# Causal attention by head pairs in two token halves, with the mask preset in PSUM

### What does this kernel compute?

```python
xn = (x - mean) / sqrt(var + 1e-5)
Q, K, V = (einsum('bmd,hdk->bhmk', xn, P) for P in (P_q, P_k, P_v))   # per head 512 x 64
logits  = Q @ K.T / sqrt(64), -inf above the diagonal
weights = softmax(logits)
x = x + einsum('bhmv,hdv->bmd', weights @ V, P_o)
```

### What was edited?

The unit of work becomes a pair of heads with one half of the tokens (256): 16 units, the first 8 with the first half. Query, key and value are made per unit, with a bank each; keys and values of all pairs are kept. The scores of the two heads of a tile are issued next to each other, with `qT` and `kT` in different row halves, into a bank per tile and head. There the mask stands already: ScalarE copies it from SBUF, and the scores accumulate onto it (`start=False`); at the start 16 matmuls open the four banks. The weighing by the reciprocal sums goes from VectorE to GpSimd, the copies of query, key, value and mixed output from ScalarE to VectorE, and all copies of transposed blocks to ScalarE. All engines' orders are new, with the units in a pipeline of nine steps.

```diff
-            def score(m):
-                ...
-                for k, rows in enumerate(BANK_ROWS):
-                    ...
-                    for i in rows:
-                        c0, keys = ROW[i][1], (i + 1) * P
-                        pe.matmul(sc[k][:, c0:c0 + keys], qT[half, p % 2, i * P:(i + 1) * P], kT[half, p % 2, 0:keys],
-                                  start=True, stop=False, skip_group_check=True)
-                        mm = pe.matmul(sc[k][:, c0 + i * P:c0 + keys], shared.identb[:], diag[:],
-                                       start=False, stop=True, skip_group_check=True)
-                    mm.then_inc(scored, 1)
+            def score(u, i):
+                ...
+                keys = (t + 1) * P
+                for h in range(2):
+                    mm = pe.matmul(SCORE[i][h][:, 0:keys], qT[rows(h), u % 2, i * P:(i + 1) * P], kT[rows(h), pair_of(u), 0:keys],
+                                    start=False, stop=True, skip_group_check=True)
+                mm.then_inc(scored[i], 1)
...
+                pe.matmul(QUERY[:, 0:TWO], w_q[:, pair_of(u), :], xn[:, tokens_of(u)], start=True, stop=True).then_inc(q_done, 1)
...
+                for j in range(keys + 1):
                     for h in range(2):
+                        v = val[:, pair_of(u), j, rows(h)]
+                        if j < keys:
+                            mm = pe.matmul(MIX[rows(h), 0:TWO], v, pT[:, u % 2, h, j:j + keys + 1:keys, :],
+                                            start=(j == 0), stop=False, skip_group_check=True)
+                        else:
+                            mm = pe.matmul(MIX[rows(h), P:TWO], v, pT[:, u % 2, h, 2 * keys, :],
+                                            start=False, stop=True, skip_group_check=True)
...
+            for bank in SCORE[1] + SCORE[0]:
+                for k in range(TILES):
+                    mm = pe.matmul(bank[:, k * P:(k + 1) * P], shared.identb[:], shared.identb[:], start=(k == 0), stop=True,
+                                   skip_group_check=True)
+                mm.then_inc(opened, 1)
...
+            for n in range(-8, UNITS):
+                turn(n + 3, 1, 0)
+                turn(n + 3, 0, 0)
+                query(n + 6)
+                key(n + 8)
+                score(n + 5, 0)
+                value(n + 7)
+                project_out(n)
+                mix(n + 2)
+                turn(n + 4, 0, 1)
+                turn(n + 4, 1, 1)
+                score(n + 6, 1)
...
+            def preset(u, i, h):
+                ...
+                    if u >= 1:
+                        act.wait_ge(exped[1][h], u)
+                keys = (t + 1) * P
+                act.copy(SCORE[i][h][:, 0:keys], mask[:, T - keys:T]).then_inc(masked[i][h], 1)
...
+            for n in range(-8, UNITS):
+                turned_out(n + 3, 1, 1)
+                preset(n + 5, 0, 0)
+                preset(n + 5, 0, 1)
+                turned_out(n + 3, 1, 0)
+                turned_out(n + 3, 0, 0)
+                exponentials(n + 5, 1, 1)
+                exponentials(n + 5, 1, 0)
+                preset(n + 6, 1, 1)
+                preset(n + 6, 1, 0)
+                exponentials(n + 5, 0, 0)
+                exponentials(n + 5, 0, 1)
+                turned_out(n + 4, 0, 1)
...
+            for n in range(-8, UNITS):
+                attention_out(n + 1)
+                maxima(n + 5, 1, 1)
+                maxima(n + 5, 1, 0)
+                reciprocals(n + 4, 0)
+                biases(n + 5, 1)
+                query_out(n + 6)
+                key_out(n + 8)
+                maxima(n + 5, 0, 1)
+                maxima(n + 5, 0, 0)
+                add(n)
+                biases(n + 5, 0)
+                reciprocals(n + 5, 1)
+                value_out(n + 7)
...
+            def weigh(u, i, h):
+                ...
+                some = probs[i][:, u % 2, h, 0:keys]
+                pool.tensor_tensor(some, some, rtotal[:, u % 2, i, h:h + 1].to_broadcast([P, keys]), ALU.mult).then_inc(weighed[i][h], 1)
```

More of the change, by code:

```diff
@@ L669, in rwkv_ffn @@
     return mem
+UNITS = 2 * PAIRS
 def causal(nc, shared, ins, before):
@@ L701, in causal @@
-        BANK_COLS = [[0], [1, 3], [2]]
-        ROWS_BEFORE = [1, 3, 4]
-        s = mem.sem
-        cleared, warmed = s("cleared"), s("warmed")
-        const_in, diag_done = s("const_in"), s("diag_done")
-        xn_ready = s("xn_ready")
+        qT, kT = mem.sb("qT", [P, 2, TWO]), mem.sb("kT", [P, PAIRS, T])
+        val = mem.sb("val", [P, PAIRS, TILES, P])
+        probs = [mem.sb(f"probs{i}", [P, 2, 2, (3 + i) * P]) for i in range(2)]
+        pT = mem.sb("pT", [P, 2, 2, 7, P])
+        top, bias = mem.sb("top", [P, 2, 2, 2]), mem.sb("bias", [P, 2, 2, 2])
@@ new lines, in causal @@
+        total, rtotal = mem.sb("total", [P, 2, 2, 2]), mem.sb("rtotal", [P, 2, 2, 2])
+        oT = mem.sb("oT", [P, 2, TWO])
+        hat = mem.sb("hat", [P, TILES, P])
+        stats, moments = mem.sb("stats", [P, TILES, 6]), mem.sb("moments", [P, TILES, 2])
+        vareps, rstd = mem.sb("vareps", [P, TILES]), mem.sb("rstd", [P, TILES])
+        warm = mem.sb("warm", [P, 2])
+        ps = [mem.bank(f"b{k}") for k in range(8)]
+        QUERY, KEY, VALUE = ps[0], ps[3], ps[2]
+        SCORE = ((ps[6], ps[7]), (ps[4], ps[5]))
@@ new lines, in causal @@
+        TURN = ((ps[1], ps[1]), (ps[2], ps[3]))
+        MIX, OUT = ps[0], ps[3]
+        NORM = (ps[2], ps[1])
+        s = mem.sem
+        cleared, warmed, mask_in, opened = s("cleared"), s("warmed"), s("mask_in"), s("opened")
+        pair = lambda name: (s(name + "0"), s(name + "1"))
+        four = lambda name: (pair(name + "0_"), pair(name + "1_"))
+        turned, stated, aggregated, vareps_done = (s(n) for n in ("turned", "stated", "aggregated", "vareps_done"))
+        rstd_done, hat_done, back, xn_ready = (s(n) for n in ("rstd_done", "hat_done", "back", "xn_ready"))
@@ L708, in causal @@
         q_done, k_done, v_done = s("q_done"), s("k_done"), s("v_done")
         q_out, k_out, v_out = s("q_out"), s("k_out"), s("v_out")
[L710 to L717, removed]
-        w_q, w_k, w_v, w_o = (shared.w_heads[:, k, :, :] for k in range(4))
+        masked, topped, exped, weighed, p_turned, pT_out = (
+            four(n) for n in ("masked", "topped", "exped", "weighed", "p_turned", "pT_out"))
@@ L719, in causal @@
+        rows = lambda h: slice(DH * h, DH * h + DH)
+        turns_of = lambda u, i: u + 1 if i else u + 1 - PAIRS
         block = ctx.enter_context(nc.Block())
@@ L722, in _, with query @@
         def _(sp):
-            sp.dma_start(diag_in[:], ins["c_diag"]).then_inc(const_in, 16)
+            sp.dma_start(mask[:, T - P:T], ins["c_diag"]).then_inc(mask_in, 16)
         @block.tensor
         def _(pe):
-            def query(p):
-                if p >= PAIRS:
+            def query(u):
+                if not exists(u):
                     return
[L732 to L736, removed]
@@ L738, in key @@
-            def key(p):
-                if p >= PAIRS:
-                    return
[L741 to L745, removed]
-                    return
[L747 to L750, removed]
+                pe.wait_ge(xn_ready, half_of(u) + 1)
@@ new lines, in query, with key @@
+                if 1 <= u < 5:
+                    pe.wait_ge(q_out, u)
+                elif u >= 5:
+                    pe.wait_ge(oT_out, u - 4)
+                pe.matmul(QUERY[:, 0:TWO], w_q[:, pair_of(u), :], xn[:, tokens_of(u)], start=True, stop=True).then_inc(q_done, 1)
+            def key(u):
+                if not exists(u):
+                    return
+                pe.wait_ge(xn_ready, half_of(u) + 1)
+                if 1 <= u < 5:
+                    pe.wait_ge(k_out, u)
+                elif u >= 5:
+                    pe.wait_ge(pT_out[1][1], u - 4)
+                pe.matmul(KEY[:, 0:TWO], w_k[:, pair_of(u), :], xn[:, tokens_of(u)], start=True, stop=True).then_inc(k_done, 1)
@@ new lines, in value @@
+            def value(u):
+                if not exists(u):
+                    return
+                pe.wait_ge(xn_ready, half_of(u) + 1)
+                if u < 1:
+                    pe.wait_ge(xn_ready, 1)
+                elif u < 4:
+                    pe.wait_ge(v_out, u)
+                else:
+                    pe.wait_ge(pT_out[1][0], u - 3)
+                for i in range(2):
+                    t = tile_of(u, i)
+                    mm = pe.matmul(VALUE[:, i * P:(i + 1) * P], xn[:, t * P:(t + 1) * P], w_v[:, pair_of(u), :],
+                                    start=True, stop=True, skip_group_check=True)
@@ L771, in turn @@
[L771 to L781, removed]
@@ L783, in mix @@
-            def mix(p):
-                if p < 0:
-                    return
[L787 to L792, removed]
-                    for h in range(2):
-                        half = slice(DH * h, DH * h + DH)
```

(273 more changed lines are left out.)

98 lines of the change are left out of this document (14 added, 84 removed).

### What does the profiler show before the change?

One profiled execution on the slowest core, in us unless ns is written; L12 is line 12 of the kernel. 1 busy time (PEld: TensorE's weight loads), 2 busy tenths in 40 slices (PEclk: granted clock), 3 DMA queues, 4 the chain that ended last, 5 costly groups with the idle time before them and its releaser, 6 DMA issues. The chain is left out here.

```text
span 748.7 us, 21567 instructions; the slowest of 8 cores (734.9 to 748.7 us)
## 1 busy us (share of the span) xinstructions
PE 639.4 (85%) x8400; PEld 394.0 (53%) x8400; DVE 535.9 (72%) x1134; ACT 389.3 (52%) x814; POOL 407.2 (54%) x305
## 2 busy tenths in 40 slices
PE   1744776999999966699999999999999999999966
PEld 0421232455555532357566666656665667576754
DVE  3799742245655546578889888988878898889842
ACT  1511652225444423466666666666666666667651
POOL 1134100000000006998988988998889888988821
PEclk9975687569998997799999999999999999999997
DMA  8910000000000002213152324424242424222310
GB/s 210 327 41 0 1 0 4 0 1 1 1 1 1 0 3 99 64 48 86 38 163 60 116 70 132 116 59 131 72 116 59 144 58 117 58 67 60 85 32 7
DMA packets 24292, 49.54 MB, mean 66 GB/s; under 512 B 4800, under 2 KB 8640, under 8 KB 23296
## 3 DMA queue, kind: packets, MB, share of 16 engines
q1 hardware_dynamic: 23232, 47.11, 21.8%
q10 hardware_dynamic: 960, 1.06, 0.5%
HBM read 22.85 MB, written 0.26 MB: 31 GB/s over the span
## 5 line engine op out<-in xcount | busy, mean ns | idle before, releaser
L1782 POOL TENSOR_TENSOR lay_rn<-lay_n2c,all_minus_half 128x16 f32<-128x16 f32 x48 | 139.8, 2913 | 25.2 <-DVE lay_n2c L1589 23.8
L1791 POOL TENSOR_TENSOR lay_qka<-lay_qkc,lay_qks 128x512 f32<-128x512 f32 x96 | 121.3, 1275 | 16.4 <-DVE lay_qks L1573 16.4
L1146 PE MATMUL lay_b<-all_w_qkv,all_x 128*128 128x512 f32 x192 | 99.7, 634 | 6.3 <-DVE all_x L1704 2.9
L1802 POOL TENSOR_TENSOR all_w_heads<-lay_qka,lay_rn 128x512 f32<-128x512 f32 x96 | 98.8, 1051 | 0.0
L115 POOL TENSOR_TENSOR lay_ln_rstd<-lay_ln_vareps,all_minus_half 128x4 f32<-128x4 f32 x1 | 1.0, 1007 | 158.1 <-DVE lay_ln_vareps L109 158.1
L1573 DVE TENSOR_TENSOR lay_qkc<-lay_b,lay_cos 128x512 f32<-128x512 f32 x96 | 65.6, 684 | 9.9 <-POOL lay_sin L1772 4.1
L1413 ACT ACTIVATE lay_sq<-lay_b 128x512 f32<-128x512 f32 x96 | 57.7, 603 | 28.9 <-DVE lay_qks L1573 25.7
L1197 PE MATMUL lay_b<-all_ident,all_w_heads 128*128 128x128 f32 x384 | 54.2, 281 | 18.6 <-POOL all_w_heads L1802 18.6
L1583 DVE TENSOR_REDUCE lay_n<-lay_sq 128x16 f32<-128x1024 f32 x48 | 58.0, 1209 | 10.7 <-ACT lay_sq L1413 10.0
L1197 PEld LDWEIGHTS lay_b<-all_ident,all_w_heads 128*128 128x128 f32 x384 | 46.2, 144 | 37.1 <-POOL all_w_heads L1802 26.4
L1573 DVE TENSOR_TENSOR lay_qks<-lay_b,lay_sin 128x512 f32<-128x512 f32 x96 | 65.3, 680 | 0.0
(11 more groups left out here) (206 smaller groups left out, 1298.3 us busy)
## 6 DMA issues: line engine op xcount, KB each, us to landing
lay_val<-lay_v_tok SPq DMA_DIRECT2D x144, 128.0 KB, 2.4
all_w_qkv<-w_qkv SPq DMA_DIRECT2D x6, 1536.0 KB, 8.0
lay_val<-lay_v_tok SPq DMA_DIRECT2D x94, 64.0 KB, 2.0
all_w_o<-w_o SPq DMA_DIRECT2D x6, 512.0 KB, 5.1
all_w_heads<-w_heads SPq DMA_DIRECT2D x1, 2048.0 KB, 13.8
all_w<-w SPq DMA_DIRECT2D x6, 341.0 KB, 4.9
all_w<-w SPq DMA_DIRECT2D x6, 192.0 KB, 5.5
rwkv_w_kvr<-w_kvr SPq DMA_DIRECT2D x1, 768.0 KB, 14.4
```

The lines of the kernel that those rows point to most:

```text
L1146: pe.matmul(ps[PROJ[w][m % 2][j]][:], x0[:, at:at + P], w_qkv[:, l % 2, c0:c0 + BANK], start=True, stop=True).then_inc(proj[w][j], 1)
L1782: pool.tensor_tensor(rn[:, m % 2, w, :], n2c[:, m % 2, w, :], shared.minus_half[:, 0:HEADS], ALU.pow).then_inc(rnorm[w], 1)
L1791: pool.tensor_tensor(cut(qka[:, w, :], j), cut(qkc[:, w, :], j), cut(qks[:, w, :], j), ALU.add).then_inc(rotated[w][j], 1)
L1802: pool.tensor_tensor(heads(qkr[:, m % 2, w, :])[:, :, j * HALF:(j + 1) * HALF], cut(qka[:, w, :], j), rn[:, m % 2, w, :].unsqueeze(2).to_b ...
```

### How long did it take before?

| what | value |
|---|---|
| time, median of 3 runs | 754.37 us (751.87 to 770.07) |
| time of the profiled execution | 750.56 us |
| its span, slowest core | 748.7 us (the cores: 734.9 to 748.7) |
| PE busy | 639.4 us, 85% |
| DVE busy | 535.9 us, 72% |
| ACT busy | 389.3 us, 52% |
| POOL busy | 407.2 us, 54% |
| `causal`, first transposes of x to last addition | 119.2 to 277.9 us |

### What did the forecast say?

The prediction took TensorE to bound the causal stage: 3.1 us saved per pair, 25 for eight pairs, 27 at the clock granted, less 9 for stalls, fill and drain, is 18, so 753 becomes 735 us, range 723 to 750.

### Faster or slower?

| what | before | after |
|---|---|---|
| time, median | 753.12 us (4 runs) | 698.61 us (4 runs, 692.0 to 699.85) |
| ratio, 95% interval | | 0.927 [0.916, 0.937] |
| time of the profiled execution | 750.56 us | 699.85 us |
| its span, slowest core | 748.7 us | 697.8 us |

A forecast was written before the change was run, and what follows sets the result against it.

The forecast's parts named there:

- The bound: Causal stage, 19% of the span: TensorE is the bound, busy for 136.1 of 139 us.
- Overlap of row halves: Scores in alternating row halves, separate banks, overlap as the mix's column halves do: 2.9 to 3.2 us per pair.
- Work saved: TensorE, causal stage: overlap and no masks remove 4 us of a pair's 15.5; net 3.1 per pair, 25 for eight.
- the halved tokens: Query, key, output projection and mix on TensorE: give back about 0.2 us each, 0.8 to 1.0 per pair.
- Stalls, fill and drain: Causal stage: 6 us for stalls around four score banks, 3 us for the longer pipeline's fill and drain.
- the 80 us foreseen: ScalarE, causal stage: 28 us of exponentials plus 52 us of presets and turned copies, making 80.
- 75 foreseen: VectorE, causal stage: gains the projections' copies and loses weighing, about 75 us.
- GpSimd's 3.2 us per head: GpSimd weighing 1280 columns per head: about 3.2 us from 1.05 us for 512 columns, 52 us in all.
- The clock: TensorE, causal stage: mean clock of 0.84, first stretch at half clock; no gain in clock forecast.
- 27 at the clock granted: TensorE, causal stage: the 25 us saved over eight pairs counts as 27 us at the granted clock.
- the 9 charged: Causal stage: 6 us for stalls and 3 for fill and drain, taken off the 27 us gain.

### Why was the prediction wrong: the work was sized well, the clock was not?

The prediction was 735 us (723 to 750) and the kernel took 698.6. The direction held; the size was off by a factor of three, 18 us against 54.5.

**The main cause.** The change acts twice on TensorE, which bounds the causal stage, 151.5 us long before and 101.0 after. It has 26 us less work there, of which running two heads' scores in the two row halves of the array at once gives 16.3 us (putting both heads in one half made the stage 117.3 us long instead of 101.0, and the kernel 724.7 us). And it runs at 2.4 GHz (on three of eight cores after the first 6 us), where the old kernel spent the first 25 to 50 us of the stage at 1.2 GHz and dipped again later: 24.2 us of the stage's 50.5.

**The bound.** The prediction said that TensorE bounds the stage, busy 136 of 139 us. That was right, and stayed right: 98.3 of 101.0 us.

**Overlap of row halves.** The prediction inferred it from the weighing of the values, whose column halves overlap, and it held: two heads' 512-column scores take 1.06 us, as one head's did, and a pair's scores 2.96 us (1.06, 0.84, 0.63 and 0.43), as foreseen with 2.9 to 3.2. The Trainium skill, page "TensorEngine Tiling (Array Packing)", section "Theoretical Speedup", has up to a factor of two for dimensions of 64 or less; the trace agrees once a fixed 0.2 us is taken off each: 1.71 us serial against 0.86.

**Work saved.** The prediction took a pair of heads' scores from 7.0 us to about 3.0 and gave 0.9 back for the halved tokens, 25 us in all; 26.3 were measured. By the starts of the groups in the timelines, scores and masks held TensorE 56 us in the old order at full clock (16 heads of 3.49) and hold it 24 now, and the other matmuls together hold it 7 us longer (6 to 8 were charged). Of the 32 us, 17 are the overlap (41 us with both heads in one half). The rest is, as an estimate, 9 for 64 masks at 0.14 each and 6 for half as many groups of 64-row scores at 0.2. But the 9 was the price of a mask between 64-row scores: added by matmul in the new kernel, two by two behind the scores, the masks made the stage only 1.5 us longer (102.5, and the kernel 707.3). Most of what the masks cost was thus the alternation, and the copies into PSUM were hardly needed to save it. With the old kernel's scores over all 128 rows a head took 2.55 us in place of 3.49, masks included. The Trainium skill, page "TensorEngine Tiling (Array Packing)", section "Key Properties", says that changing the tiling mode drains the engine; the 0.2 us per group agree with it in kind, though no run here separates a drain from other costs of the alternation.

**Stalls, fill and drain.** The prediction charged 9 us for them, and this was the second step that missed. TensorE is idle for 2.7 us of the new stage, less than the old one's 5.6. ScalarE did come to the 80 us foreseen, VectorE to 65 (75 foreseen) and GpSimd to 45 (52), and their orders fit beneath TensorE's. (GpSimd's 3.2 us per head did not follow from 1.05 us for 512 columns, which gives 2.6; 2.8 were measured.)

**The clock, the step that failed.** The prediction read the half clock in the rows, took it as a property of the stage that the change would leave as it was, and turned 25 us of work into "27 at the clock granted" (at the mean clock of 0.84 it would be 30, and the forecast 732 us). It didn't ask what kept the clock low. Two things in the old kernel did. TensorE was idle for 4.1 us in the normalisation; the new kernel puts its opening matmuls there and has 1.4 us left. And the 64-row scores behind it, with masks between them, kept the clock down though TensorE was over 90% busy. With the idle stretch of the old kernel filled, its clock still fell at the scores, and the loss went from 24.2 us to 11.3. With 128-row scores instead it was 4.8 to 7.3 us on four cores, and 16.9 on four that were at a granted 0.81 already ahead of the stage. With both edits the clock stayed up and the loss was 1.2 us; that kernel took 714.8 us, some 11 of what it gained being work and not clock. The new kernel can bear the idle stretch: with 3.15 us of it put back the clock fell and was back within 5 us, at 700.3 us, which can't be told from 698.6.

What in the new kernel brings the clock back so fast is open. With both heads' scores in one row half, so serial 64-row scores again, the clock stayed up on seven of eight cores, so the row count alone isn't the whole of it. The larger amount of 128-row work between the scores may be the rest, but no run tested that.

Had the loss been counted as recoverable, 25 of work and 24 of clock less the 9 charged would have come to 40 us, and the time to 713; without the charge, to 704.

### What carries over to other kernels?

A stretch in which the matmul engine is busy and its granted clock is half is not a constant of the stage: ask what the engine did before the clock fell and what it has been doing since, try a change of each, and count the loss as something that a change can win or lose. Heads of 64 belong next to each other in the two row halves (here in separate banks); in this trace the second added no time. Group matmuls of one shape, since here small full-array matmuls between half-array ones cost more than their own columns.

### What did the runs show of the hardware?

- A group of 64-row f32 scores between 128-row matmuls costs some 0.2 us beyond its columns at 2.4 GHz: 1.06 against 0.86 us for 512 columns, and 1.91 us for twice as many passes (0.86 x 2 + 0.2).
- TensorE at over 90% busy can stay at 1.2 GHz for 25 to 50 us (125.7 to 164 us on the slowest core of the old kernel). With the idle stretch ahead of it filled, the clock still fell in the first 20 us of the scores, to a mean of 0.54 on one core; with 128-row scores as well it stayed at 1.00 there.
- An idle stretch of 3.15 us in the new kernel brought the clock down on all eight cores, and it was back within 5 us.
- In one execution, of the old kernel with 128-row scores, four cores, two of each die, stood at a mean of 0.81 for 50 us while the others were at 1.00, and at 0.81 already ahead of the edited stage. This is open.
- A 128 x 512 f32 copy of the mask from SBUF into PSUM took ScalarE as long as one of a transposed block out of PSUM, 0.60 us against 0.59.
